# First normalised tile of a convolution split between ACT and DVE, with a shorter affine chain and two weight parts turned ahead

## The diff under test

In `affine`'s place, the second layer's shift is computed with one dependent operation less after the root: `-(mean) - b2` is formed before the root, and the last operation multiplies and adds in one. Of the convolution's first tile ACT normalises columns 0 to 255 and DVE columns 256 to 511; `turn` waits for DVE's half before its third transpose. TensorE turns weight parts 4 and 5 in front of the convolution's turns, part 6 stays in turn 1, and ACT copies part 5 ahead of the first layer norm's root.

```diff
-                for part in range(AT_ONCE):
+                for part in range(6):
                     turn_weights(part)
                 def turn_others(t, s, j, at):
-                    if t < 2:
-                        for part in ((4,), (5, 6))[t]:
-                            turn_weights(part)
+                    if t == 1:
+                        turn_weights(6)
...
                         take(3)
                         take(4)
+                        take(5)
                 def take_after(t, s, j, at):
                     if t == 0:
-                        take(5)
                         take(6)
...
-                link(dve.tensor_tensor(mv2[:, 0:1], mv2[:, 0:1], vec[:, V_B2:V_B2 + 1], ALU.add))
+                link(dve.scalar_tensor_tensor(out=aff2[:, 1:2], in0=mv2[:, 0:1], scalar=-1.0, in1=vec[:, V_B2:V_B2 + 1],
+                                              op0=ALU.mult, op1=ALU.subtract))
                 dve.wait_ge(root_done, 1)
-                affine(dve, link, mv2[:, :].unsqueeze(1), aff2[:, :].unsqueeze(1), vec[:, V_G2:V_G2 + 1], vec[:, V_BE2:V_BE2 + 1], aff2_ok)
+                link(dve.reciprocal(mv2[:, 0:1], aff2[:, 0:1]))
+                link(dve.tensor_tensor(aff2[:, 2:3], vec[:, V_G2:V_G2 + 1], mv2[:, 0:1], ALU.mult))
+                dve.scalar_tensor_tensor(out=aff2[:, 3:4], in0=aff2[:, 2:3], scalar=aff2[:, 1:2], in1=vec[:, V_BE2:V_BE2 + 1],
+                                         op0=ALU.mult, op1=ALU.add).then_inc(aff2_ok, 1)
...
                     for b in range(TB):
+                        if t == 0 and b == 2:
+                            pe.wait_ge(half_y, 1)
                         ins = pe.transpose(pTr[:, P * b:P * b + P], yT[:, s, P * b:P * b + P], ident[:, :])
...
-                    act.activation(yT[:, s, :], tile_of(OP, t), ACT.Identity, scale=aff2[:, 2:3], bias=aff2[:, 3:4]).then_inc(y_done, 1)
+                    width = 2 * P if t == 0 else TC
+                    act.activation(yT[:, s, 0:width], tile_of(OP, t)[:, 0:width], ACT.Identity, scale=aff2[:, 2:3], bias=aff2[:, 3:4]).then_inc(y_done, 1)
...
                     if t == 0:
                         dve.wait_ge(graph_ok, 1)
+                        dve.wait_ge(aff2_ok, 1)
+                        dve.tensor_scalar(yT[:, s, 2 * P:TC], tile_of(OP, t)[:, 2 * P:TC], aff2[:, 2:3], aff2[:, 3:4],
+                                          ALU.mult, ALU.add).then_inc(half_y, 1)
```

More of the change, by code:

```diff
@@ L853, in convolution @@
             hi_done, lo_done = late_scope.sem("hi_done_c"), late_scope.sem("lo_done_c")
+            half_y = late_scope.sem("half_y")
             first_hi, first_lo, y_done, tr_done, x1_done, xb_done, mx_done, mixed_done, prod_done = (
```

## The computation

```python
def _batchnorm(x, gamma, beta):
    mu, var = jnp.mean(x, axis=0), jnp.var(x, axis=0)
    return (x - mu) * jax.lax.rsqrt(var + EPS) * gamma + beta
...
h = jax.nn.relu(_batchnorm(agg @ W1.T + b1, g1, be1))
out = _batchnorm(h @ W2.T + b2, g2, be2)
x = _layernorm(x + out)
h = jnp.einsum('bjf,kfo->kbjo', x, W)
x = _layernorm(x + diag(adj) @ h[0] + triu(adj) @ h[1] + tril(adj) @ h[2] + bias)
...  # block 2: two graph layers and four LSTMs over windows; block 3: attention over edges
```

## Where the time went without the edit

| what | value |
|---|---|
| time, median of 3 runs | 628.91 us (628.28 to 630.03) |
| the profiled execution's own time | 629.4 us |
| its span | 627.7 us |
| PE busy | 601.2 us (96%) |
| DVE busy | 514.3 us (82%) |
| ACT busy | 471.2 us (75%) |
| POOL busy | 163.8 us (26%) |
| mean granted TensorE clock | 0.992 |

### Profiler output for the unedited kernel

One profiled execution on the slowest core, in us unless ns is written; L12 is line 12 of the kernel. 1 busy time (PEld: TensorE's weight loads), 2 busy tenths in 40 slices (PEclk: granted clock), 3 DMA queues, 4 the chain that ended last, 5 costly groups with the idle time before them and its releaser, 6 DMA issues.

```text
span 627.7 us, 11305 instructions
## 1 busy us (share of the span) xinstructions
PE 601.2 (96%) x3806; PEld 517.9 (83%) x3806; DVE 514.3 (82%) x1446; ACT 471.2 (75%) x869; POOL 163.8 (26%) x259
## 2 busy tenths in 40 slices
PE   6999979999999999999999999999997999999995
PEld 5884369999989986778899899887776888878894
DVE  4997878888678869999988887877889899758997
ACT  3887868999764568888788676766579999856765
POOL 3224529999763000000000000000223575300000
PEclk9999999999999999999999999999998999999998
DMA  4434012111000000000000000000000000001222
GB/s 131 139 106 125 1 34 68 52 51 35 2 2 1 1 0 2 2 0 1 2 1 1 2 0 2 1 1 1 0 2 1 4 5 14 4 14 52 69 68 85
DMA packets 32801, 16.94 MB, mean 27 GB/s; under 512 B 1980, under 2 KB 32744, under 8 KB 32744
## 3 DMA queue, kind: packets, MB, share of 16 engines
q1 hardware_dynamic: 31688, 15.69, 8.5%
q10 hardware_dynamic: 1056, 0.52, 0.3%
HBM read 11.76 MB, written 4.46 MB: 26 GB/s over the span
## 4 chain that ended last, share of the span: by engine, by line
PE 84%; ACT 7%; DVE 5%; issue 1%; SPq 1%; DMA 0%; POOL 0%; ACTq 0%; DVEq 0%
PE banks L1328 35%; PE banks L973 6%; PE banks L741 4%; PE banks L1650 3%; PE banks L608 3%; PE banks L1523 2%; PE banks L1512 2%; PE banks L1148 2%; PE banks L1673 2%; PE banks L1138 2%; PE banks L1120 2%; PE banks L954 2%; PE banks L956 2%; PE banks L955 2%; PE banks L1637 2%; PE banks L1497 2%
## 5 line engine op out<-in xcount | busy, mean ns | idle before, releaser
L1338 ACT ACTIVATE G<-banks,lstm_b 128x512 f32<-128x512 f32 (+1 forms) x252 | 153.0, 636 | 49.1 <-PE banks L1328 39.4
L1328 PE MATMUL banks<-T_hi,WT_hi 128*128 128x512 f32 (+1 forms) x252 | 94.7, 376 | 1.2 <-DVE S_lo L1385 0.6
L1328 PE MATMUL banks<-T_hi,WT_lo 128*128 128x512 f32 (+1 forms) x252 | 93.9, 372 | 0.0
L1328 PE MATMUL banks<-T_lo,WT_hi 128*128 128x512 f32 (+1 forms) x252 | 93.8, 372 | 0.0
L1460 POOL TENSOR_TENSOR hs<-T_hi,T_lo 128x512 f32<-128x512 f32 x16 | 21.4, 1342 | 260.3 <-DVE T_lo L1385 252.1
L1377 DVE TENSOR_TENSOR G<-G 128x512 f32<-128x512 f32 (+1 forms) x72 | 47.0, 652 | 16.3 <-ACT G L1344 15.0
L120 DVE BATCH_NORM_STATS2 n_st<-z 128x6 f32<-128x128 f32 x252 | 55.0, 281 | 2.2
L1328 PEld LDWEIGHTS banks<-T_hi,WT_hi 128*128 128x128 f32 x252 | 47.3, 188 | 10.9 <-ACT G L1338 1.1
L1328 PEld LDWEIGHTS banks<-T_hi,WT_lo 128*128 128x128 f32 x252 | 47.5, 188 | 8.3
L1328 PEld LDWEIGHTS banks<-T_lo,WT_hi 128*128 128x128 f32 x252 | 47.4, 188 | 7.2
L1328 PE MATMUL banks<-S_hi,WT_hi 128*128 128x512 f32 (+1 forms) x144 | 51.9, 361 | 0.0
(11 more groups left out here) (256 smaller groups left out, 1572.8 us busy)
## 6 DMA issues: line engine op xcount, KB each, us to landing
xs_c<-in_x_dram SPq DMA_DIRECT2D x16, 256.0 KB, 2.7
out_dram<-os_ SPq DMA_DIRECT2D x15, 256.0 KB, 2.3
xs_a<-in_x_dram SPq DMA_DIRECT2D x14, 256.0 KB, 2.8
Wn<-in_L_gnn_Wih_dram SPq DMA_DIRECT2D x4, 256.0 KB, 4.2
score_rows<-sT SPq DMA_DIRECT2D x64, 4.0 KB
Wn<-in_L_gnn_Whh_dram SPq DMA_DIRECT2D x3, 256.0 KB, 4.7
xs_a<-in_x_dram ACTq DMA_DIRECT2D x2, 256.0 KB, 3.9
eT<-score_rows SPq DMA_DIRECT2D x2, 128.0 KB, 1.9
```

The costliest lines, as they stand in the source:

```text
L1328: ins = pe.matmul(cols(ts.banks[g], ts), w, h, start=(i == 0), stop=(i == len(parts) - 1))
L1338: act.activation(cols(G[:, ts.slot, g, :], ts), cols(ts.banks[g], ts), ACT.Tanh if g == G_ else ACT.Sigmoid, bias=lstm_b[:, 4 * ts.pi + g: ...
```

## Expected

No engine was taken as full; a chain from engine to engine bounds the stretch. 0.19 us on DVE and 0.35 to 0.4 on ACT gave 0.5 to 0.6 us off some 629: 628.3 us, range 626.9 to 629.7.

## Timing with the edit

The edit hardly moved the run time (+0.21%).

The changed kernel takes 630.25 us (median of 20 runs, 629.19 to 631.05) and the kernel before 628.32 us in the 20 runs beside it (627.71 to 630.61). The ratio is 1.0021, 95% interval 1.0011 to 1.0031: slower by about 1.3 us by the ratio, while the two medians lie 1.93 us apart. The time is above the range of the prediction, which ended at 629.7 us. The profiled execution took 631.05 us, with a span of 629.3 us and a mean granted clock of 0.988.

The account below looks back on a forecast made before the run.

Parts of the forecast that it names:

- DVE's half: Convolution's first tile: 128 columns at 0.28 us, so 0.35 to 0.55 us beside ACT, hardly later than ACT's part.
- the moved transposes: Two weight parts turned ahead of the convolution: eight transposes, under 1.1 us, falling into TensorE's idle stretch.
- nothing else is added: Whole kernel: no further cost, so some 0.6 us of 629 is gained if all of it reaches the end.
- The sum: Second layer's root to the added tile: shorter DVE chain and split tile together bring 0.5 to 0.6 us.
- The operation less on DVE: After the second layer's root: one of four dependent one-column operations leaves the chain, 0.16 us and its issue, say 0.19.
- ACT's half tile: Convolution's first tile: whole 0.76 us, half about 0.41 as a cast of 256 columns, so 0.35 to 0.4 saved.
- The copies of three weight parts: On ACT ahead of the root: ACT sat idle there; the sixth part's copy clears ACT before the cast at 88.06.
- The way that I had named for a slower outcome: Weight copies or DVE's part end late, shared banks' order worsens later pipelines' phase: 631.0 us; chance of over 0.3% slower 0.07.

## Review

### Why the prediction was wrong

The forecast was 628.3 us (range 626.9 to 629.7), no change that matters; the change made the kernel slower by 0.21% (interval 0.11% to 0.31%), with medians of 630.25 us against 628.32. That the ratio stayed within 0.3%, to which a chance of 0.82 was given, is luck: a gain of 0.40 us that was counted and a loss of 1.39 us that was not made it.

**The main cause.** The eight transposes of weight parts 4 and 5 no longer stand among the transposes of the convolution's first two tiles. TensorE then does 12 transposes there (1.72 us busy) instead of 20 (2.59 us), rests, and its granted clock falls from 1.00 to 0.50, the 1.2 of its two levels of 1.2 and 2.4 GHz, by the time the first mixing starts (the twelve matmuls of the adjacency's parts with the first tile's rows). The last copy of this tile's mixed rows starts 3.75 us after the first mixing matmul, not 2.36: 1.39 us lost on the chain that ended last. Three runs show that it is this: with the transposes put back in their old places the changed kernel took 628.58 us, ratio 0.9999; with eight needless transposes added in TensorE's rest it took 628.90 us, ratio 0.9993; and the kernel before with nothing but the transposes moved ahead took 631.09 us, ratio 1.0032. In the one profile of each, the clock in the mixing was 1.00 in the first two and 0.50 in the third. From the first mixing matmul to the next tile's transposes it took 2.16 us before and 3.55 and 3.98 in two profiles of the changed kernel; in the three runs it took 2.15, 2.16 and 3.63.

**The step that failed.** The prediction put the moved transposes down as free, because they fall into a stretch in which TensorE does nothing, and said that nothing else is added. The stretch was idle, and filling it cost nothing. What was not costed is the place that they left. The sum has no term for the clock: it stood at 1.00 all through that part of the profile before, and was taken as given, where it hung on what TensorE did between the tiles. The missing term measured 1.39 us at the first mixing.

The Trainium skill, "TensorE: Matmul & The Clock Gate", section "What's actually happening", says that the throttled state is the default and that activity releases it. The traces agree as far as they go: stretches wholly inside a fall read 0.50 and those outside 1.00, and with eight transposes more the clock stayed at 1.00.

**The gain was there, a little smaller than the sum.** I counted 0.5 to 0.6 us from the root of the second layer's variance to the added tile; 2.80 us became 2.40, so 0.40. The operation less on DVE brought 0.13 us (root to ACT's start, 1.19 to 1.06) and not 0.19, since the fused operation that ends the chain takes 0.22 us where the plain one took 0.16. ACT's half tile takes 0.61 us of the chain where the whole took 0.82: 0.21 saved, not 0.35 to 0.4. The other 0.06 fell away between the half tile and the addition. Two readings were off. The whole was put at 0.76, half of a pair that took 1.52 us, but the two overlap, and one alone took 0.81. The half was sized by a cast of as many columns, 0.41 us, but the cast has no scale and no bias from a column of SBUF; at 512 columns a plain copy on ACT took 0.59 us in the profile before, and this operation 0.81.

The Trainium skill, "ScalarE: Activation LUTs", section "What ACT_TABLE_LOAD costs", gives about 186 ns and 0.833 ns for each column, and some 93 ns more for each operand that is a column of SBUF. Worked out from these figures of the Trainium skill, an estimate is 0.40 us for 256 columns plain and 0.585 us with both operands. The trace has 0.40 for the cast and 0.599 for the half tile, so it agrees.

**What held.** DVE's half (0.41 us) ended before ACT's and delayed nothing. The copies of three weight parts ahead of the layer norm's root delayed nothing either: ACT was idle for 0.65 us before that root, waiting for DVE. The way that I had named for a slower outcome, copies or DVE's half ending late and a worse phase of the pipelines, at 631.0 us, is therefore not what happened, though its time is near the measured one. Where the turns were put back and the copies were not, the copies did end late: ACT waited 0.92 us for the turn of part 5 and the root came late, which used up the gain.

**From the gain and the loss to the end.** 1.39 lost less 0.40 won is 1.0 us. From the root of the second layer's variance to the last product of the convolution it is 91.0 us before (81.76 to 172.8) and 92.2 after (82.55 to 174.8), 1.2 us more, the ratio's 1.3 us within its interval; in a second profile of the changed kernel it is 92.7 (81.11 to 173.8), and with the transposes moved alone 92.8 (82.05 to 174.8). The profiled execution of the changed kernel also lost about 1.7 us to a fall of the clock near 52 us, in code that was not changed (31.40 us from there to the root, against 29.71). That fall is missing from the second profile, which has the loss at the mixing all the same; how much it adds to the medians was not measured. These lines have the last start of the convolution's products, before and after:

```profile
L973 PE MATMUL banks<-W3s,mixed x384: 270/275/275, 91.7 to 172.8; 128*128 128x128 f32 x192
```

```profile
L979 PE MATMUL banks<-W3s,mixed x384: 270/275/275, 93.4 to 174.8; 128*128 128x128 f32 x192
```

Some 0.2 us more are lost between the first mixing and there. With the needless transposes the same count goes from 81.99 to 172.9, 90.9 us, so of 0.41 us saved at the first mixing 0.1 was left. The lead over the kernel before, 0.18 us at the first mixing, melts little by little: the convolution's products start 0.15 us earlier near 103 us, 0.08 near 118.6 and 0.05 near 134.2. What takes these 0.2 to 0.3 us in the full pipeline stays open.

**What stays open on the clock.** The last rest alone does not decide. With the turns put back TensorE rested 2.54 us and kept 1.00; in the changed kernel it rested 2.60 us and lost it; with the turns moved alone the clock fell among the last transposes, ahead of a rest of only 1.76 us. Nor does the sum of the work: from 80 to 89 us, ahead of the mixing, TensorE was busy for 5.46 us in the changed kernel, which met the mixing at half clock, and for 4.67 before, where the clock held. How much work, and how placed, would have been enough was not measured.

### What to carry to other kernels

Moving TensorE's work into its idle time was not free here: ask of each stretch that such work leaves whether TensorE still has enough to do there to keep its clock, above all just ahead of matmuls on which everything waits. A term as small as 0.4 us was outweighed here by a dozen matmuls, most of them at half clock (1.4 us). Where a handover has such a rest, a few needless transposes can be worth their time, and the granted clock by stretch, not the span, tells whether they work.

### What was not expected of the hardware

A kernel got faster by doing more: eight transposes that nobody reads took the changed kernel from 630.07 us (629.40 to 631.43) to 628.90 us (627.76 to 629.65) on the same chip. And the same unchanged code near 52 us ran at a clock of 0.50 in one execution of the changed kernel and at 1.00 in another, so one profile's clock in a stretch need not be the next one's; the place that the change emptied was the steadier one, at half clock in both profiles.
